# Un-normalised logits, moved reciprocals, registers and masks in the last batch of a decoder layer

## The diff under test

In the last batch the router's logits are computed from rows that are not normalised: the transposes take `rows` as soon as the second residual is added, and `centre_logits` adds the row mean times the negative sum of the router's weights (`router_sums`, on TensorE in step 5). The factor 1/std goes into the scale of the exponent. The normalisation itself uses `tensor_scalar`. In step 2 of the last batch the reciprocals of the softmax come ahead of the cross step's residual, and in step 3 the output matmuls come ahead of the transposes. TensorE loads the registers of the segments in step 6, VectorE half in step 6 and half in step 7. All masks are made after the reciprocals of step 7, in one form. GpSimd's expert product of step 4 comes in step 5. The last sums are made by row tile in four pieces and no longer in two by halves of the columns.

```diff
-STAGED_AT = {"product": 2, "x1": 5, "exp": 9, "std": 12, "rows": 16, "logits": 18, "counts": 19, "perm": 22}
-MULTIPLIED_AT = {"product": 2, "rows": 12, "logits": 13, "counts": 17, "perm": 19, "starts": 21}
-EARLY_MASKS = 10
+STAGED_AT = {"product": 2, "x1": 5, "exp": 9, "std": 13, "logits": 17, "perm": 17}
+MULTIPLIED_AT = {"product": 2, "rows": 9, "logits": 10, "counts": 14, "perm": 16, "starts": 17}
...
+                    for m in ((), (4, 5))[l == 5] if last and l in (4, 5) else (l,):
+                        e_ap = experts[:, bass.ds(b * STEPS + m, 1), :, :].rearrange("p a k o -> p (a k o)")
+                        nc.gpsimd.tensor_tensor(e_ap, e_ap, tern_h[:, :], ALU.mult).then_inc(experts_ready, 1)
...
+            act.wait_ge(x2_normed, B)
             nc.scalar.activation(last_rows[:, :, 0, :], last_y[:, :, :], ACT.Copy, scale=XN_UNIT).then_inc(lb["rows_hi"], 1)
...
-                    i = nc.vector.scalar_tensor_tensor(dst[:, t, :], src[:, t, :], mv_[:, t, 0:1], rstd_[:, t:t + 1].to_broadcast([P, H]), ALU.subtract, ALU.mult)
+                    i = nc.vector.tensor_scalar(dst[:, t, :], src[:, t, :], mv_[:, t, 0:1], rstd_[:, t:t + 1], ALU.subtract, ALU.mult)
...
                     if last and l == AT_COLUMNS:
+                        dve.wait_ge(lb["rw_in_bank"], 1)
+                        nc.vector.tensor_copy(rw_sum, proj[:, 0, 0:E_N]).then_inc(lb["rw_sum"], 1)
                         dve.wait_ge(tl["tables"], 1)
-                        sorted_at.extend(load_seg(mybir.EngineType.DVE, 1, E_N, (NA - 1) * P))
+                        sorted_at.extend(load_seg(mybir.EngineType.DVE, 1, 0, E_N // 2, (NA - 1) * P))
                     if last and l == 7:
-                        sorted_masks(0, EARLY_MASKS, True)
+                        sorted_at.extend(load_seg(mybir.EngineType.DVE, 1, E_N // 2, E_N, (NA - 1) * P))
...
+                    reciprocals(v, l)
                     if last and l == 2:
                         post_dve(b - 1, 4)
-                    reciprocals(v, l)
-                    if last and l == 2:
                         second_stats(b - 1)
...
                     if last and l == 7:
-                        sorted_masks(EARLY_MASKS, SEGS, False)
+                        sorted_masks()
...
+            def centre_logits():
+                dve.wait_ge(logits_in_bank, B)
+                dve.wait_ge(stats2_ready, 2 * B)
+                dve.wait_ge(lb["rw_sum"], 1)
+                for t in range(TT):
+                    i = nc.vector.scalar_tensor_tensor(logit[:, t, :], rw_sum, mv2[:, t, 0:1], y_flat[:, t * E_N:(t + 1) * E_N], ALU.mult, ALU.add)
+                i.then_inc(logits_read, 1)
...
-            stages(STAGED_AT["rows"])
-            dve.wait_ge(lb["rows_hi"], 1)
-            nc.vector.scalar_tensor_tensor(last_rows[:, :, 1, :], last_y[:, :, :], XN_UNIT, last_rows[:, :, 0, :],
-                                           ALU.mult, ALU.subtract).then_inc(lb["rows_lo"], 1)
             stages(STAGED_AT["logits"])
-            take_logits(LAST, y_flat)
+            centre_logits()
             post_dve(LAST, 7)
...
-            stages(STAGED_AT["counts"])
+            dve.wait_ge(lb["rows_hi"], 1)
+            nc.vector.scalar_tensor_tensor(last_rows[:, :, 1, :], last_y[:, :, :], XN_UNIT, last_rows[:, :, 0, :],
+                                           ALU.mult, ALU.subtract).then_inc(lb["rows_lo"], 1)
...
-            stages(STAGED_AT["perm"])
             dve.wait_ge(lb["x_in_bank"], 2)
...
-            for o in range(2):
-                dve.wait_ge(lb["half_done"], o + 1)
-                half = banks[:, HALVES[o]:HALVES[o] + 2, :].rearrange("p t (n x) -> p t n x", x=2)
-                nc.vector.tensor_reduce(last_yT[:, o], half[:, :, 0:P, :], AX.X, ALU.add).then_inc(lb["yT"], 1)
+            dve.wait_ge(lb["half_done"], 2)
+            for s_ in range(TT):
+                for o in range(2):
+                    half = banks[:, HALVES[o] + s_, :].rearrange("p (n x) -> p n x", x=2)
+                    i = nc.vector.tensor_reduce(last_yT[:, o, s_, :], half[:, 0:P, :], AX.X, ALU.add)
+                i.then_inc(lb["yT"], 1)
...
-                    if last and l == AT_LOGITS:
-                        pe.wait_ge(x2_normed, b)
...
-                        transposes(post, proj[:, bank(4, "K"), :]).then_inc(x2T_in_bank, 1)
...
                         output(v - 2, (l - 2) % STEPS)
+                    if last and l == AT_LOGITS:
+                        pe.wait_ge(x2_normed, b)
...
+                        transposes(post, proj[:, bank(4, "K"), :]).then_inc(x2T_in_bank, 1)
...
+                    if last and l == AT_TABLES:
+                        router_sums()
                     if last and l == AT_COLUMNS:
                         sort_columns()
+                        pe.wait_ge(tl["tables"], 1)
+                        out_at.extend(load_seg(mybir.EngineType.PE, 0, 0, E_N, (NA - 1) * H))
+                        extra_e.extend(load_seg(mybir.EngineType.PE, 2, 0, EXTRA, E_N - 1))
...
+            def router_sums():
+                pe.wait_ge(lb["ones"], 1)
+                pe.wait_ge(proj_read_by_act, PRE + N_USE * LAST + USE0[5])
+                pe.wait_ge(proj_read_by_dve, PRE + N_ROPE * LAST + ROPE0[5])
+                for kc in range(KC):
+                    i = mm(proj[:, 0, 0:E_N], ones_f, rw_sb[:, kc, :], start=(kc == 0), stop=(kc == KC - 1))
+                i.then_inc(lb["rw_in_bank"], 1)
...
             def sort_columns():
                 pe.wait_ge(tl["row_experts"], 1)
+                pe.wait_ge(lb["rw_sum"], 1)
...
             batches(pe, body)
-            pe.wait_ge(tl["tables"], 1)
-            out_at = load_seg(mybir.EngineType.PE, 0, E_N, (NA - 1) * H)
-            extra_e = load_seg(mybir.EngineType.PE, 2, EXTRA, E_N - 1)
...
-            pe.wait_ge(x2_normed, B)
+            pe.wait_ge(x2_ready, B)
...
-            transposes(last_y, ot).then_inc(x2T_in_bank, 1)
+            transposes(rows[:, NA:NT, :], ot).then_inc(x2T_in_bank, 1)
...
-            pe.wait_ge(lb["yT"], 2)
             for s_ in range(TT):
+                pe.wait_ge(lb["yT"], s_ + 1)
```

More of the change, by code:

```diff
@@ L180, in program @@
         tile_f = small[:, 264:264 + E_N]
+        rw_sum = small[:, 304:336]
+        ones_f = last_yT[:, :, :, :].rearrange("p a b n -> p (a b n)")[:, 0:P]
         last_start, last_edge, last_place = small[:, 432:464], small[:, 464:465], small[:, 496:498]
@@ L226, in program @@
         lb = {n: sem("last_" + n) for n in ("rows_hi", "rows_lo", "onehot", "counts", "chain", "places", "perm", "tables", "x_in_bank", "x_copied", "x_added",
-                                            "slots", "scattered", "back", "half_done", "yT", "y_in_bank", "cleared")}
+                                            "slots", "scattered", "ones", "rw_in_bank", "rw_sum", "centred", "back", "half_done", "yT", "y_in_bank", "cleared")}
         back = [sem(f"tl_back{m}") for m in range(NA // 2)]
@@ L257, in program, with load_seg @@
         PARTS = ((0, 0), (0, 1), (1, 0))
-        def load_seg(engine, table, n, top):
+        def load_seg(engine, table, a, b, top):
             return nc.values_load_multi_w_load_instructions(
-                seg_i[0:1, table, 0:n], engines=[engine], min_val=0, max_val=top,
+                seg_i[0:1, table, a:b], engines=[engine], min_val=0, max_val=top,
                 skip_runtime_bounds_check_because="a tile is a count of at most NA - 1 bounds, and an expert ends ahead of a bound below the rows' number")[1]
@@ L378, in body @@
                         pool.wait_ge(dve_ternary, 4)
-                    e_ap = experts[:, bass.ds(b * STEPS + l, 1), :, :].rearrange("p a k o -> p (a k o)")
-                    nc.gpsimd.tensor_tensor(e_ap, e_ap, tern_h[:, :], ALU.mult).then_inc(experts_ready, 1)
+                    for m in ((), (4, 5))[l == 5] if last and l in (4, 5) else (l,):
+                        e_ap = experts[:, bass.ds(b * STEPS + m, 1), :, :].rearrange("p a k o -> p (a k o)")
+                        nc.gpsimd.tensor_tensor(e_ap, e_ap, tern_h[:, :], ALU.mult).then_inc(experts_ready, 1)
                     if l == 3 and not last:
@@ L550, in post_act @@
                         i = nc.scalar.activation(logit[:, t, :], logit[:, t, :], ACT.Exp, bias=lnm[:, t:t + 1],
-                                                 accum_out=lsum[:, t:t + 1])
+                                                 scale=rstd2[:, t:t + 1] if isinstance(p, int) and p == LAST else 1.0, accum_out=lsum[:, t:t + 1])
                     i.then_inc(logit_exp_ready, 1)
@@ L774, in body @@
                         ternary()
+                    if l == 4 and not last:
+                        norm_apply(b + 1)
                     if first and l in LATE_LO:
                         split_lo(LATE_LO[l])
-                    if l == 4 and not last:
-                        norm_apply(b + 1)
                     if not first and not last:
@@ L795, in body @@
```

(28 more changed lines are left out.)

## The computation

```python
x = x + attn(layernorm(x), wq, wk, wv, wo)
x = x + softmax(where(mask, -inf, (ctx @ Wq.T + bq) @ (ctx @ Wk.T + bk).T / 8 * layernorm(x)))
h = layernorm(x)
logits = h @ router_w.T                      # 32 experts
top1_w, top1_idx = max(softmax(logits)), argmax(logits)
w = clip(round(weight / 0.5), -1, 1) * scale[:, None]
x = x + top1_w * (h @ (w * mask[top1_idx]).T)
```

## The kernel as it stood

| | |
|---|---|
| time, median of 3 (lowest, highest) | 357.0 us (355.11, 357.66) |
| time of the profiled execution | 355.78 us |
| its span | 353.6 us |
| TensorE busy | 310.9 us (88%) |
| VectorE busy | 238.6 us (67%) |
| ScalarE busy | 226.6 us (64%) |
| GpSimd busy | 191.2 us (54%) |
| TensorE busy, 262.0 to 279.0 us | 16.44 of 17.00 us |
| TensorE busy, 279.0 to 292.8 us | 9.50 of 13.80 us |
| TensorE busy, 292.8 to 309.6 us | 12.50 of 16.80 us |
| TensorE busy, 309.6 to 321.8 us | 9.06 of 12.20 us |
| TensorE busy, 321.8 to 344.0 us | 22.20 of 22.20 us |

### One profiled run, no edit

The page is one execution under the profiler, slowest core; times in us unless marked ns, Lnnn a source line. Parts: engine busy times, 40 slices in busy tenths (PEclk is TensorE's granted clock), DMA queues, the critical chain, the costliest instruction groups (busy, mean ns, idle before and its releaser), DMA issues.

```text
span 353.6 us, 7192 instructions
## 1 busy us (share of the span) xinstructions
PE 310.9 (88%) x2179; PEld 270.4 (76%) x2180; DVE 238.6 (67%) x869; ACT 226.6 (64%) x618; POOL 191.2 (54%) x196
## 2 busy tenths in 40 slices
PE   8897899599999989999998999997699878587990
PEld 3576788598888979898888879896598767366880
DVE  4567767944547778758667885769559686879242
ACT  2778999378868787886888697776658673120000
POOL 6556576557636765546687465655606870112062
PEclk9999999899999999999999999999589998879996
DMA  7993042505000000000000000000001130001020
GB/s 246 369 369 70 2 81 41 102 19 109 12 2 0 3 1 2 1 0 0 0 0 0 0 0 2 1 2 2 0 2 46 50 92 0 3 0 59 6 89 30
DMA packets 6252, 16.01 MB, mean 45 GB/s; under 512 B 784, under 2 KB 3024, under 8 KB 6224
## 3 DMA queue, kind: packets, MB, share of 16 engines
q0 software_dynamic: 2192, 7.28, 8.7%
q1 hardware_dynamic: 3728, 7.90, 6.4%
q10 hardware_dynamic: 304, 0.49, 0.5%
HBM read 17.73 MB, written 2.13 MB: 56 GB/s over the span
## 4 chain that ended last, share of the span: by engine, by line
PE 50%; DVE 19%; ACT 12%; issue 10%; POOL 4%; DMA 2%; DVEq 1%; SPq 0%; ACTq 0%; POOLq 0%
PE banks L1167 7%; PE banks L1132 7%; PE banks L1149 5%; PE banks L1178 5%; PE banks L1396 4%; ACT pp L493 3%; PE banks L1339 3%; PE banks L1138 3%; PE banks L1168 3%; PE banks L1158 3%; PE banks L1147 3%; DMA experts<-in_wq_dram 2%; ACT qs L449 2%; DVE xnrow L627 2%; POOL scratch_rows L392 2%
## 5 line engine op out<-in xcount | busy, mean ns | idle before, releaser
L321 POOL TENSOR_TENSOR qs<-qs,tab_sb 128x512 f32<-128x512 f32 (+1 forms) x48 | 54.3, 1130 | 49.1 <-ACT qs L449 49.0
L324 POOL TENSOR_TENSOR qs<-qs 128x512 f32<-128x512 f32 x32 | 41.9, 1309 | 12.0 <-DVE qs L584 8.1
L1167 PE MATMUL banks<-pp,values 128*128 128x256 f32 x128 | 41.3, 405 | 7.3 <-ACT pp L493 5.9
L448 ACT ACTIVATE qs<-banks 64x512 f32<-64x512 f32 (+1 forms) x48 | 25.1, 523 | 28.9 <-PE banks L1132 25.1
L1149 PE MATMUL banks<-kt,qs 128*128 128x264 f32 x128 | 42.5, 414 | 0.0
L380 POOL TENSOR_TENSOR experts<-experts,tern_h 128x512 f16<-128x512 f16 (+1 forms) x32 | 39.7, 1243 | 1.8 <-DVE tern_h L696 1.8
L1178 PE MATMUL banks<-w_hi,oT_hi 128*128 128x256 f32 x128 | 39.7, 310 | 0.0
L1178 PE MATMUL banks<-w_lo,oT_hi 128*128 128x256 f32 x128 | 36.8, 287 | 0.0
L1178 PE MATMUL banks<-w_hi,oT_lo 128*128 128x256 f32 x128 | 36.6, 286 | 0.0
L584 DVE TENSOR_TENSOR oT_lo<-banks,oT_hi 128x512 fp32r<-128x512 f32 x32 | 22.0, 688 | 20.3 <-ACT oT_hi L442 20.2
L1158 PE MATMUL banks<-con_all,pp 128*128 128x128 f32 x192 | 28.5, 288 | 6.1 <-ACT pp L519 3.7
(11 more groups left out here) (219 smaller groups left out, 881.5 us busy)
## 6 DMA issues: line engine op xcount, KB each, us to landing
experts<-in_masks_dram POOLq DMA_DIRECT2D x8, 512.0 KB, 6.9
experts<-in_wq_dram SPq DMA_DIRECT2D x4, 512.0 KB, 13.4
xscore<-scratch_rows SPq DMA_DIRECT2D x4, 264.0 KB, 3.1
experts<-in_wo_dram SPq DMA_DIRECT2D x2, 512.0 KB, 13.0
spill<-in_wo_dram SPq DMA_DIRECT2D x2, 512.0 KB, 12.7
rows<-in_x_dram SPq DMA_DIRECT2D x1, 768.0 KB, 14.0
experts<-in_wk_dram SPq DMA_DIRECT2D x1, 512.0 KB, 4.5
tab_sb<-in_tables_dram SPq DMA_DIRECT2D x1, 512.0 KB, 8.6
```

Source lines behind the costliest of these rows:

```text
L321: nc.gpsimd.tensor_tensor(sw, sw, (sin_sb if width == 1 else sinq_sb)[:, :].unsqueeze(1).to_broadcast([P, width, S]), ALU.mult).then_inc(s ...
L324: nc.gpsimd.tensor_tensor(dst, dst, sw, ALU.add).then_inc(rotation_done, 1)
L1167: mm(ot[:, h * S:(h + 1) * S], values[:, 0, g * D:(g + 1) * D], pT[:, h, 0:S], start=True, stop=False)
```

## Expected

The prediction took one chain through all engines at the end of the kernel as the bound: 2.0 + 1.0 + 2.8 - 0.85 + 0.45 = 5.4 us, taken as 5.2 us off 357.0 us, giving 351.8 us, range 348.5 to 355.2.

## On the chip

The kernel now needs 3.3% less time.

The changed kernel takes 344.83 us (median of 4 runs, 344.01 to 345.17), beside 356.55 us for the kernel before (4 runs, 355.11 to 357.66): a ratio of 0.967, 95% interval 0.963 to 0.972. The profiled execution took 345.17 us and its span is 342.7 us, where it was 353.6 us.

A forecast was written before the change was run, and what follows sets the result against it.

The forecast's parts named there:

- the chain at the end of the kernel: Last batch's attention, routing, unbroken TensorE stretch and write-out: one chain through all engines; a wait shortened there arrives at the end.
- The moves in steps 2 and 3 of the last batch: Last batch, step 3: twelve output matmuls (2.56 us) move ahead of the transposes into their wait for normalised rows; 2.0 us.
- Registers, reciprocals and masks of steps 6 and 7: Last batch: masks after the reciprocals, registers loaded ahead of the last scores; about 2.5 us, 1.0 us net of costs.
- The logits from un-normalised rows: Last batch's routing: VectorE's 1.76 us wait for ScalarE, the 0.69 us residual and one 0.40 us staging go; 2.8 us.
- From the logits to the last expert matmul: Tail: three 0.40 us stagings leave, the residual returns, four more segments fall behind the last copy; 0.85 us lost.
- The sums by row tile: End of the kernel: the first tile's transposes overlap the second's half of 1.29 us; 0.45 us.
- The way named to the other side: Steps 3, 6, 7: register loads, copy and late masks eat gains, step 3 gives nothing; 357.5 us; within 1% 0.26, slower 0.06.

## Looking back

### Why the prediction was wrong

The forecast was 351.8 us, 5.2 us less than before, and the kernel takes 344.83 us, 11.7 us less and below the whole range. The direction came out. The step that failed is the one that all others start from: that the path to be shortened is the chain at the end of the kernel, in the last batch. It put at nothing what the change does to the normalisation of the next batch's rows in the first batch, and that is the main cause of the measured outcome: 6.06 of the 10.92 us that the trace is ahead at its last write. The counted terms were 5.4 us together and came to 4.86 us, with the moves of steps 2 and 3 near their size partly by luck and the end of the kernel the worst sized.

- **The early normalisation, counted as nothing: 6.06 us.** By so much the last small VectorE instruction of the chunk choice, held side by side in both traces, stands ahead in step 1 of the last batch, before any of the counted terms acts. Two edits bring it. The new order: in step 4 the call that normalises the next batch's rows, `norm_apply(b + 1)`, comes ahead of the residual of the last weight slice, `split_lo` (the shortened diff leaves this out). The new form: the normalisation is `tensor_scalar` in every batch. Before, in step 4 of the first batch the normalised rows of the second came 5.35 us behind the attention's own VectorE work (1.63 us of the residual, 3.72 of their own), TensorE stood 3.87 us for them, and the 22 matmuls behind that ran at a mean clock of 0.61. With the new order alone the kernel took 350.93 us, with the new form alone 350.76 us, with both 350.29 us (ratio 0.989, 0.980 to 0.998), beside 355.3 us for the kernel before; and the changed kernel without both took 351.81 us, 7.0 us more than with them. In the traces this place in the first batch gives 5.0 us, of which 1.63 are the residual's time, 1.84 the shorter normalisation and 1.60 the clock, and the form gives 1.0 us more over the second and third batch. The trace of the kernel before pointed there: one such `scalar_tensor_tensor` takes 0.48 us when free, but those of the next batch's rows had a mean of 1.05 us, beside TensorE's 3.87 us.
- **The moves in steps 2 and 3 of the last batch, 2.0 us: 2.2 us.** From step 1 to step 4 of the last batch the lead of the same VectorE instruction grows by 2.23 us (6.06 to 8.29), and with the moves put back the changed kernel took 347.1 us, 2.3 us more. The size came out, but only in part as reasoned, that twelve output matmuls fill the wait for the normalised rows. TensorE's waits in the two steps were, in the kernel before:

```profile
248.69 1.54 PE L1158 MATMUL banks<-con_all,pp 128*128 128x128 f32 x6 [3.37 <-ACT pp L519]
...
252.44 1.12 PE L1075 MATMUL banks<-con_all,post 128*128 128x128 f32 x4 [2.21 <-DVE post L627]
```

  The first of them is cut in the changed kernel, which fits the earlier reciprocals, which were not counted:

```profile
240.01 0.88 PE L1171 MATMUL banks<-con_all,pp 128*128 128x128 f32 x6 [0.74 <-ACT pp L521]
```

  The output matmuls, now ahead of the normalised rows, wait 2.49 us themselves, for VectorE, and the transposes of the normalised rows still wait 1.18 us. The waits shrink by 1.17 us in all (5.58 to 4.41); the rest of the 2.2 us fits a higher clock, as in the six transposes shown (1.54 to 0.88 us). Which of the two moves brings how much was not run apart, and the 2.3 us of the run without them are not the same 2.2: in its trace the two steps lose 1.4 us, and 2.0 us are lost in the expert matmuls at the end, at a clock of 0.55 over 4.6 us.
- **Registers, reciprocals and masks of steps 6 and 7, 1.0 us: 0.76 us.** The cost was seen: the scores of step 7 lose 1.4 us to the registers loaded ahead of them (8.03 us ahead in step 6, 6.60 in step 7), and the earlier reciprocals and transposes give it back with 0.76 us over by the first residual (9.05 us ahead, against 8.29 in step 4). Part of that is clock again: the last transposes and output matmuls take 3.60 us before (292.82 to 296.42 us, clock 0.55) and 2.09 us after (283.68 to 285.77 us, 1.00), though TensorE then waits 1.91 us for VectorE.
- **The logits from un-normalised rows, 2.8 us: 3.1 us** from the first residual (9.05) to the maximum of the logits (12.15).
- **From the logits to the last expert matmul, 0.85 us lost: 1.51 us lost.** Counted were 1.2 us won by three stagings that leave the way to the last copy of the permuted rows, 0.3 us lost by the residual that comes back into it, and 1.75 us lost by four segments more behind that copy. The four segments cost what was counted: from the first `last_segment` matmul to the end of the last one it is 21.58 us before and 23.31 after. But from the maximum of the logits to the first `last_segment` matmul only 0.22 us were won (12.15 to 12.37 us ahead) and not 0.9: the residual costs its 0.2, one segment fewer stands ahead of that matmul (0.44 us), and the three stagings won nothing. The kernel before shows why, in VectorE's and TensorE's timelines:

```profile
319.96 0.15 DVE L1043 CAST last_i<-small 128x1 int32<-128x1 f32 x1
```

```profile
321.78 0.61 PE L1339 MATMUL banks<-experts,pp 128*128 128x256 f16 x4 [1.25 <-DVE kt L584]
```

  The wait is put down to the staging of `kt`, but the matmul reads `pp`, which was staged earlier. From the end of the table (320.11 us) it is 1.67 us to the matmul, and in the changed kernel, with no staging ahead of the copy, it is 1.67 us again (308.02 + 0.15 to 309.84). Between them TensorE's program loads 17 starts into registers; that this load is what takes 1.67 us was not run by itself.
- **The sums by row tile, 0.45 us: 0.28 us** from the end of the last `last_segment` matmul to the last write (344.24 to 348.36 us before, 333.60 to 337.44 after). From the first sum on it is 0.50 us (4.30 to 3.80 us), but that sum starts 0.2 us later behind the matmuls, as it now waits for both halves of the columns.

The way named to the other side, that the late registers and masks eat the gain and that step 3 gives nothing because VectorE sets its pace, came in its parts and not in its sum: the registers cost step 7's scores 1.4 us and TensorE does wait 2.49 us for VectorE in step 3, but steps 2 and 3 gave 2.2 us and steps 6 and 7 ended 0.76 us ahead.

### What to carry to other kernels

Look for the waits of the bounding engine over the whole span before working out the ones that a change is named for: TensorE standing 3.87 us once in the first batch went with 5 us there, and a swap of two calls alone won 4.81 of them. Work that another engine stands for (the next batch's rows) goes ahead of work that nothing waits for yet (a weight residual). Two edits that cure the same wait and the same clock fall do not add up: in the first batch the new order alone won 4.81 us, the new form alone 3.80, both together 4.94. And a trace is one execution: the 14 times of the kernel before lie 5.2 us apart, and in three of the kernels of the experiments 0.8 to 2.0 us of the time at the end came from a clock that was below full in the last expert matmuls (0.50 to 0.81 over their first 3.5 to 4.2 us), which the edits of the experiments leave as they are.

### What the runs showed of the hardware that was not expected

The normalisation slowed beside GpSimd. Free, one instruction took 0.48 us in the old form and 0.41 us in the new. In the kernel before, the two took 1.37 and 2.50 us, and they ended 0.28 and 0.29 us after GpSimd's expert product (62.55 + 2.13) and its rotation (65.80 + 1.29); between these two GpSimd issued the loads of the masks. VectorE's two, then GpSimd's lines of the kernel before:

```profile
63.59 1.37 DVE L627 SCALAR_TENSOR_TENSOR xnrow<-rows,small 128x256 f32<-128x256 f32 x1
64.88 2.50 DVE L627 SCALAR_TENSOR_TENSOR xnrow<-rows,small 128x256 f32<-128x256 f32 x1
```

```profile
62.55 2.13 POOL L380 TENSOR_TENSOR experts<-experts,tern_h 128x512 f16<-128x512 f16 x1
64.62 1.17 POOL L343 DMA_DIRECT2D experts<-in_masks_dram  x2
65.80 1.29 POOL L321 TENSOR_TENSOR qs<-qs,tab_sb 128x512 f32<-128x512 f32 x1
```

The same lag stands in the other traces, wherever a normalising instruction was slowed: with the new order alone the two ended 0.28 us behind GpSimd's two instructions (62.87 and 64.17 us, behind 62.59 and 63.89), and in the changed kernel, in the new form, 0.15 us behind (62.77 and 63.95 us, behind 62.62 and 63.80). GpSimd was slowed too: its expert product took 2.13 us where the weight residual ran beside it and 1.21 us in the changed kernel. The Trainium skill, page "SBUF — State Buffer", section "SBUF: two separate sides", says that a VectorE instruction with two SBUF inputs and a GpSimd instruction that reads SBUF exclude each other, and the later one waits out the whole of the other; the four ends of the old form given here, each 0.28 or 0.29 us behind GpSimd's, agree with it. Why the second one of the kernel before was not through during the issue of the masks (1.17 us, with no rotation yet) is not explained by that: in the new form at the same place the second took 0.40 us during that issue (from 64.78 us). No run took it apart.

The clock fell at another matmul behind the same stand. With 2.49 us of idle ahead of the same twelve output matmuls it fell ahead of the first of them in one kernel (the two moves of steps 2 and 3 alone) and within the ninth in the changed kernel, and 1.6 us of the moves' gain hung on that. With 3.37 and 3.34 us of idle ahead of the same six transposes these took 1.54 us in the kernel before and 0.87 us in the changed kernel without the two moves.
